# An audio tower layer on one core: node counts through a 32 by 93 matrix, the last expert unit inside the edge loop, chunk maxima by halving

**Profiler page.** How to read it: one execution, slowest core, us unless ns; L and a number is a source line. 1 busy time by engine, 2 the same in 40 slices (tenths; PEclk the granted TensorE clock), 3 DMA queues, 4 the chain that set the end, 5 groups by cost and what they waited for, 6 DMA issues and landing times.

```text
span 780.3 us, 7469 instructions
## 1 busy us (share of the span) xinstructions
PE 495.0 (63%) x2384; PEld 361.4 (46%) x2384; DVE 563.4 (72%) x1351; ACT 185.9 (24%) x246; POOL 242.5 (31%) x238
## 2 busy tenths in 40 slices
PE   1999960005779579878588746868783140489964
PEld 1666720004669457566473423424451020478854
DVE  5978879999759487888775698796808949613353
ACT  0221310001240231404022214214020100154663
POOL 1000000887777205200006888677730000000000
PEclk9999965556695759988867566756755665689986
DMA  4330040000000000000001000001010000000001
GB/s 150 90 117 1 1 172 13 1 0 1 0 1 2 1 1 1 1 2 1 0 1 21 7 6 6 5 6 6 5 5 0 0 0 0 1 1 0 0 1 39
DMA packets 21299, 13.03 MB, mean 17 GB/s; under 512 B 16024, under 2 KB 17942, under 8 KB 21008
## 3 DMA queue, kind: packets, MB, share of 16 engines
q1 hardware_dynamic: 14848, 9.47, 4.1%
q0 software_dynamic: 6144, 1.04, 2.1%
q10 hardware_dynamic: 272, 2.10, 0.7%
HBM read 11.50 MB, written 1.10 MB: 16 GB/s over the span
## 4 chain that ended last, share of the span: by engine, by line
PE 41%; DVE 39%; ACT 6%; issue 5%; DVEq 5%; POOL 2%; DMA 2%; ACTq 0%; SPq 0%; POOLq 0%
PE ps L1471 8%; PE ps L1677 6%; DVE eroom L1281 5%; PE ps L1717 4%; DVE tok L1084 4%; PE ps L1658 3%; DVE eroom L1288 3%; DVE room L997 2%; PE ps L1604 2%; PE ps L1507 2%; POOL gs L590 2%; PE ps L1490 2%; PE ps L1554 2%; PE ps L1491 2%; DVE eroom L1078 1%
## 5 line engine op out<-in xcount | busy, mean ns | idle before, releaser
L590 POOL DMA_INDIRECT gs<-src_table,sidx x96 | 121.3, 1264 | 101.3 <-DMA src_table<-tok 72.6
L571 POOL DMA_INDIRECT routed<-kint,posi x96 | 113.2, 1180 | 30.4 <-issue 30.4
L1471 PE MATMUL ps<-ident,tok 124*64 124x124 f32 (+1 forms) x168 | 29.1, 358 | 138.4 <-DVE tok L1058 121.6
L1677 PE MATMUL ps<-eroom,ident 124*124 124x480 f32 x96 | 54.2, 732 | 70.0 <-DVE eroom L1288 70.0
L1471 PEld LDWEIGHTS ps<-ident,tok 124*64 124x64 f32 (+1 forms) x168 | 28.2, 208 | 139.4 <-issue 88.8
L1677 PEld LDWEIGHTS ps<-eroom,ident 124*124 124x124 f32 x96 | 22.9, 246 | 103.7 <-DVE eroom L1288 77.0
L558 POOL TENSOR_TENSOR nop<-nop 1x1 f32<-1x1 f32 x5 | 1.1, 215 | 188.1 <-DMA routed<-zfill 115.8
L1649 PE MATMUL ps<-tok,w 64*128 (+1 forms) x48 | 40.4, 1018 | 4.9 <-ACT big L680 4.9
L1084 DVE TENSOR_SCALAR tok<-iota_p,p_d 128x124 bf16<-128x124 bf16 x256 | 43.3, 274 | 0.0
L1131 DVE TENSOR_REDUCE nm<-ps 124x1 f32<-124x744 f32 x24 | 22.4, 934 | 28.6 <-PE ps L1585 18.0
L1084 DVE TENSOR_SCALAR room<-iota_p,p_d 128x124 bf16<-128x124 bf16 x256 | 42.7, 268 | 0.1
(11 more groups left out here) (398 smaller groups left out, 1085.9 us busy)
## 6 DMA issues: line engine op xcount, KB each, us to landing
big<-in_x_dram SPq DMA_DIRECT2D x2, 1728.0 KB, 10.1
ebuf<-in_L_ffn_edge_index_dram ACTq DMA_DIRECT2D x1, 2048.0 KB, 8.4
tok<-in_x_dram SPq DMA_DIRECT2D x1, 1728.0 KB, 7.6
routed<-kint,posi POOLq DMA_INDIRECT x96
gs<-src_table,sidx POOLq DMA_INDIRECT x96, 2.8
tok<-in_x_dram SPq DMA_DIRECT2D x1, 1440.0 KB
tok<-in_x_dram SPq DMA_DIRECT2D x6, 125.0 KB
out_dram<-h SPq DMA_DIRECT2D x4, 168.0 KB
```

Source lines behind the costliest of these rows:

```text
L571: nc.gpsimd.indirect_dma_start(routed, bass.IndirectOffsetOnAxis(posi[:, j:j + 1], 0), kint[:, j:j + 1], None).then_inc(sent, 16)
L590: nc.gpsimd.indirect_dma_start(gs[:, k, j, :], None, src_table, bass.IndirectOffsetOnAxis(sidx[:, k, j:j + 1], 0)).then_inc(g_in[k], 16)
L1471: return mm(out_, in_, ident[0:n, 0:n], start=True, stop=True)
L1677: ins = mm(ps[0:P, 6 + k, 0:AU], ident[0:P, 0:P], vr[:, s, :], start=(s == 0), stop=(s == SC // 2 - 1))
```

**Starting point.**

- median of 3 runs: 783.5 us
- profiled execution: 782.06 us, span 780.3 us, mean granted TensorE clock 0.735 of full
- VectorE busy: 563.4 us (72%)
- TensorE busy: 495.0 us (63%)
- ScalarE busy: 185.9 us (24%)
- GpSimd busy: 242.5 us (31%)
- one-hot columns, L1084: 512 instructions, 43.3 + 42.7 us busy
- gathers, L590: 96 instructions, 121.3 us busy

**Reference program.**

```
h = _L0_tok_ref(x, ...)                               # window attention
h = h + _L0_attn_ref(_layernorm(h), ...)              # softmax attention, 4 batches
h = h + _L0_ffn_ref(_layernorm(h), ..., edge_index)   # graph attention and experts
h = h + _L1_attn_ref(_layernorm(h), q_weight)
h = h + _L1_ffn_ref(_layernorm(h), weight, bias)

# inside _L0_ffn_ref
h = (x_flat @ W_gat).reshape(M, HEADS, NUM_EXPERTS)
src = concatenate([edge_index[0], loops]); dst = concatenate([edge_index[1], loops])
e = leaky_relu(a_src[src] + a_dst[dst], 0.2)
e_max = segment_max(e, dst); ee = exp(e - e_max[dst])
alpha = ee / (segment_sum(ee, dst)[dst] + 1e-16)
agg = segment_sum(h[src] * alpha[:, :, None], dst).reshape(M, HEADS * NUM_EXPERTS) + b_gat
scores = _layernorm(agg, ln_gamma, ln_beta).reshape(M, HEADS, NUM_EXPERTS).mean(1)
topk_s, topk_i = top_k(scores, 2); w = softmax(topk_s)
for ei in range(NUM_EXPERTS):
    out = out + g[..., None] * (gelu(x @ W1[ei] + b1[ei]) @ W2[ei] + b2[ei])
```

**Change tried.** The two digits of a destination are split another way (32 values by 93 instead of 24 by 124 in a 32 by 124 grid), so that the second digit's one-hot has 93 columns. It is made by one comparison of 16 columns at a time, in which a float32 row of numbers and the digits are both broadcast, instead of one instruction per column. The counts now come out as a 32 by 93 matrix, are stored to memory and read back as 124 by 24. The last expert unit moves from its place between the two parts of the edge loop into the second part, its PE half around the first `sums`, its ACT half behind the first `weights`. The largest score of a chunk's 16 edges is found by four element-wise maxima of halves instead of one strided reduction.

```
+    DP, DN = 32, 93
+    DW = 93
...
+            sp.wait_ge(csum_ready, 1)
+            sp.dma_start(bass.AP(counted.tensor, 0, [[DN, DP], [1, DN]]), csum[:, :]).then_inc(counts_stored, 16)
+            sp.wait_ge(counts_stored, 16)
+            sp.dma_start(ccnt[:, :], counted[:, :]).then_inc(counts_in, 16)
...
# ScalarE
-            experts(0, 2 * PAIRS + 1)
             with act.Fori(PAIRS, n_chunks2) as i:
-                for k in range(2):
-                    weights(i, k)
+                weights(i, 0)
+                experts_at(i + (PAIRS + 1), 0, 4 * (2 * PAIRS + 1))
+                weights(i, 1)
...
# VectorE, digits of a destination
-                nearest(p, nodes, 1.0 / U, 0.5 / U - 0.5)
-                V.scalar_tensor_tensor(u, p, float(-U), nodes, ALU.mult, ALU.add)
+                nearest(u, nodes, 1.0 / DN, 0.5 / DN - 0.5)
+                V.scalar_tensor_tensor(p, u, float(-DN), nodes, ALU.mult, ALU.add)
...
+            def hots(oh, iota, digit, c, first, last):
+                n, w = last - first, iota.shape[1]
+                return V.tensor_tensor(oh[c % 2][:, first:last, :], iota[:, :].unsqueeze(1).to_broadcast([128, n, w]),
+                                       digit[:, HC * c + first:HC * c + last].to_broadcast([128, n, w]), ALU.is_equal)
...
             def node_hots(c, first, last):
-                for n in range(first, last):
-                    ins = V.tensor_scalar(ohb[c % 2][:, n, :], iota_p[:, :], p_d[:, HC * c + n:HC * c + n + 1], None, ALU.is_equal)
+                for n in range(first, last, 16):
+                    ins = hots(ohb, iota_n, p_d, c, n, min(n + 16, last))
                 return ins
...
# VectorE, after the count
             dve.wait_ge(crow_ps, 1)
-            V.tensor_copy(crow[:, :], ps[0:P, 1, 0:TW])
-            V.tensor_copy(ccnt[:, :], ps[0:P, 2, 0:U]).then_inc(crow_in, 1)
+            V.tensor_copy(csum[:, :], ps[0:DP, 2, 0:DN]).then_inc(csum_ready, 1)
+            V.tensor_copy(crow[:, :], ps[0:P, 1, 0:TW]).then_inc(crow_in, 1)
...
+            dve.wait_ge(counts_in, 16)
             V.tensor_scalar(su[:, 0, :], ccnt[:, :], 0.5, -BIG, ALU.is_lt, ALU.mult)
...
# VectorE, in each chunk
-                V.tensor_reduce(cm[:, :, :], D0.rearrange("p s q u -> p q u s"), AX.X, ALU.max)
+                V.tensor_tensor(tops[:, 0:8], D0[:, 0:8], D0[:, 8:16], ALU.max)
                 V.tensor_tensor(D1, D0, ad[:, :, :].unsqueeze(1).to_broadcast([P, SC, H, U]), ALU.add)
                 dve.drain()
+                V.tensor_tensor(tops[:, 0:4], tops[:, 0:4], tops[:, 4:8], ALU.max)
+                V.scalar_tensor_tensor(D0, D1, 0.2, D1, ALU.mult, ALU.max)
+                dve.drain()
+                V.tensor_tensor(tops[:, 0:2], tops[:, 0:2], tops[:, 2:4], ALU.max)
+                dve.drain()
+                V.tensor_tensor(cm[:, :, :], tops[:, 0], tops[:, 1], ALU.max)
+                dve.drain()
                 V.tensor_tensor(Mx[:, :, :], Mx[:, :, :], cm[:, :, :], ALU.max)
-                V.scalar_tensor_tensor(D0, D1, 0.2, D1, ALU.mult, ALU.max)
...
# TensorE
-            hist = ps[:, 7, 0:4 * P]
+            hist = ps[:, 7, 0:4 * DW]
...
-            mm(ps[0:P, 2, 0:U], hist_sb[:, :], digit_of[:, :], start=True, stop=True)
+            mm(ps[0:DP, 2, 0:DN], digit_of[:, :], hist_sb[:, :], start=True, stop=True)
...
-            hidden(0, 2 * PAIRS + 1)
-            experts(0, 2 * PAIRS + 1)
             with pe.Fori(PAIRS, n_chunks2) as i:
-                for k in range(2):
-                    sums(i, k)
+                hidden(0, 2 * PAIRS + 1)
+                sums(i, 0)
+                experts(i + (PAIRS + 1), 0)
+                sums(i, 1)
```

More of the change, by code:

```diff
@@ L82, in audio_tower @@
     BIG = 1.0e38
-    DP = 32
+    DP, DN = 32, 93
+    assert DP * DN == P * U
+    DW = 93
     HC = 128
@@ L90, in audio_tower @@
     routed = nc.dram_tensor("routed", (ROUTED, 1), I32, kind="Internal").ap()
+    counted = nc.dram_tensor("counted", (P, U), F32, kind="Internal").ap()
     routed_chunks = bass.AP(routed.tensor, 0, [[CHUNK, NE // SC], [SC, 128], [1, SC]])
@@ L108, in audio_tower @@
         iota_b = sb("iota_b", [128, DP])
-        iota_p = sb("iota_p", [128, P], BF16)
+        iota_n = sb("iota_n", [128, DW])
         b2r = sb("b2r", [33, E * C], F32R)
@@ L240, in audio_tower @@
         oha = [eroom[:, o0:o0 + DP * HC // 2].bitcast(BF16).rearrange("p (c v) -> p c v", v=DP) for o0 in (LEFT, SC * AU - DP * HC // 2)]
-        ohb = [a.rearrange("p (c v) -> p c v", v=P) for a in (tok[:, :].bitcast(BF16), room[:, 0:HC * P])]
+        ohb = [a[:, 0:HC * DW].rearrange("p (c v) -> p c v", v=DW) for a in (tok[:, :].bitcast(BF16), room)]
         roomf = room[:, :].bitcast(F32)
@@ L255, in audio_tower @@
         other = roomf[0:P, 2 * SC * HU:2 * SC * HU + SC * U].rearrange("p (s u) -> p s u", s=SC)
+        o0 = 2 * SC * HU + SC * U
+        tops = roomf[0:P, o0:o0 + SC // 2 * HU].rearrange("p (s q u) -> p s q u", s=SC // 2, u=U)
         vr = eroom[0:P, :].rearrange("p (s a) -> p s a", s=SC)
-        hist_sb = sb("hist_sb", [128, P])
-        digit_of = sb("digit_of", [128, U])
+        hist_sb = sb("hist_sb", [128, DN])
+        digit_of = sb("digit_of", [128, DP])
+        csum = sb("csum", [DP, DN])
         ccnt = sb("ccnt", [P, U])
@@ L295, in audio_tower @@
         o0 = 2 * EC
-        chb = eroom[:, o0:o0 + BR * P // 2].bitcast(BF16).rearrange("p (s o) -> p s o", s=BR)
-        o0 += BR * P // 2
+        chb = eroom[:, o0:o0 + BR * DW // 2].bitcast(BF16).rearrange("p (s o) -> p s o", s=BR)
+        o0 += BR * DW // 2
         cha = eroom[:, o0:o0 + BR * DP // 2].bitcast(BF16).rearrange("p (s o) -> p s o", s=BR)
@@ L350, in audio_tower @@
         crow_in = sem("crow_in")
+        csum_ready = sem("csum_ready")
+        counts_stored = sem("counts_stored")
+        counts_in = sem("counts_in")
         hid_ps = sem("hid_ps")
@@ L374, in audio_tower @@
         hist_ev = sem("hist_ev")
-        ccnt_ps = sem("ccnt_ps")
         row_in = [sem("row_in0"), sem("row_in1")]
@@ L529, in _ @@
             nc.gpsimd.memset(nop[:, :], 0.0)
-            nc.gpsimd.memset(hist_sb[:, :], 0.0)
             nc.gpsimd.memset(zfill[:, :], 0).then_inc(zf_ready, 1)
@@ L547, in _ @@
                            allow_small_or_imprecise_dtypes=True)
-            nc.gpsimd.iota(iota_p[:, :], pattern=[[1, P]], base=0, channel_multiplier=0,
+            nc.gpsimd.iota(iota_n[:, :], pattern=[[1, DW]], base=0, channel_multiplier=0,
                            allow_small_or_imprecise_dtypes=True)
@@ L673, in _, with experts_at @@
             transposed(1, yT)
-            def experts(unit, at):
+            def experts_at(unit, at, g0):
                 for e in range(E):
@@ L679, in experts @@
                     act.wait_ge(ex_ps, 2 * unit + (2 * at + t + 1))
-                    nc.scalar.copy(Oe[:, bass.ds(4 * unit + (4 * at + 2 * t), 2), :, :].rearrange("p g e c -> p (g e c)"),
+                    nc.scalar.copy(Oe[:, bass.ds(g0 + 2 * t, 2), :, :].rearrange("p g e c -> p (g e c)"),
                                    ps[0:P, 4 + t, 0:2 * E * C]).then_inc(ex_ev, 1)
+            def experts(unit, at):
+                experts_at(unit, at, 4 * unit + 4 * at)
             act.wait_ge(self_arg, 1)
@@ L865, in _ @@
             dve.wait_ge(w_in, 16 * N_W)
-            V.tensor_tensor(digit_of[:, :], ident[:, 0:U], ident[:, DP:DP + U], ALU.add)
+            V.tensor_tensor(digit_of[:, :], ident[:, 0:DP], ident[:, DP:2 * DP], ALU.add)
             dve.drain()
             for j in range(2, 4):
-                V.tensor_tensor(digit_of[:, :], digit_of[:, :], ident[:, DP * j:DP * j + U], ALU.add)
+                V.tensor_tensor(digit_of[:, :], digit_of[:, :], ident[:, DP * j:DP * j + DP], ALU.add)
                 dve.drain()
@@ L1073, in plane_digits @@
                 dve.drain()
+            def hots(oh, iota, digit, c, first, last):
+                n, w = last - first, iota.shape[1]
+                return V.tensor_tensor(oh[c % 2][:, first:last, :], iota[:, :].unsqueeze(1).to_broadcast([128, n, w]),
+                                       digit[:, HC * c + first:HC * c + last].to_broadcast([128, n, w]), ALU.is_equal)
             def group_hots(c):
[L1076 to L1080, removed]
+                for n in range(0, HC, 32):
+                    hots(oha, iota_b, u_d, c, n, n + 32)
             def node_hots(c, first, last):
-                for n in range(first, last):
-                    ins = V.tensor_scalar(ohb[c % 2][:, n, :], iota_p[:, :], p_d[:, HC * c + n:HC * c + n + 1], None, ALU.is_equal)
+                for n in range(first, last, 16):
+                    ins = hots(ohb, iota_n, p_d, c, n, min(n + 16, last))
                 return ins
@@ L1091, in left_block @@
                 dve.drain()
-                V.tensor_scalar(lp[:, :], lp[:, :], 1.0, None, ALU.add)
-                dve.drain()
                 dve.wait_ge(left_used, i + 1)
@@ L1096, in left_block @@
```

(17 more changed lines are left out.)

**Outcome.** The edit saved 3.7% of the run time.

The changed kernel takes 752.6 us (median of 4 runs, 747.95 to 758.60), against 782.0 us for the kernel before on the same chips: a ratio of 0.963, 95% interval 0.9548 to 0.9712. That is 29 us less, with an interval of some 6 us either way. The profiled execution took 747.95 us, the quickest of the four, and so shows a little more than the median does.

A forecast was written before the change was run, and what follows sets the result against it. VectorE was taken to bound two attention-stage batch passages, TensorE two others, and VectorE to wait for ScalarE's weights in the edge loop. Sum: 783.5 - 13 - 12 - 0.5, about 758 us; range 749 to 768 us.

The forecast's parts named there:

- the count in the attention stage: Attention stage: 5 us on each of two passages VectorE bounds, 1.7 us on each of two TensorE bounds; 13 us saved.
- the expert unit: Edge loop: moved behind the fifth chunk's weights, the last unit returns 17 us; the sixth chunk gives some 5 away; net 12.
- the halving: Halving reads about as many elements as the reduction and mostly fills VectorE's waiting time for ScalarE: 0.5 us saved.
- The columns at the two passages where VectorE bounds: Attention-stage batch passages: blocks of 16 columns cost about 1.68 us, 0.105 us each; 5 us saved at each passage.
- the two passages where TensorE bounds: Attention-stage batch passages: the count streams 372 columns for 496, 6.86 us becoming 5.1; 1.7 us saved at each.
- The counts' way through memory: Before the first edge chunk: two transfers of 2 to 3 us each, off the path; VectorE waited 6.23 us for gathered rows.
- The narrower count of TensorE: Attention stage: TensorE's count streams 372 columns for 496, so 6.86 us becomes 5.1.
- The way to the other side: Attention stage: TensorE, with less work, gets its lower clock more often; some 42 us lost, about 800 us; slower: chance 0.02.

**Why the prediction was right, and which term was mis-sized.**

The prediction was 758 us, and 752.6 us were measured. Its sum was 13 us from the count in the attention stage, 12 us from the expert unit and half a microsecond from the halving; the runs give about 15, 13 and 0.

**The main cause.** Two parts make up the 29 us. Moving the last expert unit behind the fifth chunk's weights gained 13 us by itself (the kernel before with only that: 768.4 us, ratio 0.9833). The new count gained about 15 us more (with the old count and all else changed: 772.6 us, ratio 0.9823 against 0.963), and what carries that is that VectorE makes its one-hot columns in blocks, 47 instructions instead of 512. With one instruction for each column again, 94 wide, the kernel took 766.7 us (ratio 0.981, interval 0.975 to 0.987); with blocks of columns as wide as the old ones, 124, it took 752.7 us (0.9577, interval 0.9515 to 0.9639), like the changed kernel. So the narrower column showed no gain in the whole.

**The expert unit: mechanism and size right.** The step was that ScalarE has one unit less to end ahead of the fifth chunk's weights, that 17 us come back there, and that the sixth chunk gives some 5 back. The wait for the fifth chunk's weights fell from 23.11 to 7.73 us and that for the sixth grew from 1.16 to 5.50, which is 11.0 us net. In the kernel before with the unit alone moved they were 4.96 and 5.51, 13.8 us net; in the changed kernel with the unit alone put back, 22.79 and 1.16.

**The columns at the two passages where VectorE bounds: right in size, at one of them in part for another reason.** The step was that 16 columns of 93 cost 1.68 us, 0.105 us each, that TensorE waits for VectorE at two of the passages from one batch to the next, and that cheaper columns save 5 us at each. A column costs 7.01 / 68 = 0.103 us. The stretch from the first maximum of one batch to that of the next became 6.0 us shorter from the first to the second batch and 6.8 from the third to the fourth. At the first of these VectorE works up to the maximum with no stop, and the gain follows the time of a column: 3.7 us with blocks of 124-wide columns (0.135 us each), 1.6 us with single 94-wide ones (0.158 us). At the other the prediction put VectorE's lateness of 3.5 us down to its 68 columns, and passed over a stop of 3.33 us just ahead of them that no engine ended. All four traces with single columns have a stop of 2.8 to 4.0 us ahead of or among these columns, and none of those with blocks has one; the 124-wide blocks gained 6.3 us of the 6.8 there. So it is partly luck that 5 us was near.

**The mis-sized terms: the two passages where TensorE bounds.** The prediction gave each 1.7 us, for the shorter count alone. From the second batch to the third 6.2 us came. In the fourth batch nothing can be seen: its stretch was 34.88 us before, and 30.71, 37.88 and 35.86 us in the changed kernel, in the one with the unit put back and in the one with 124-wide blocks. One term was too small and the other did not show, so that the sum of 13 came as near to 15 as it did is luck in part.

For the second batch the prediction read VectorE's cost as time per column and passed over its stand of 10.22 us there, idle with its scores ready. That stand is found in all four traces with 512 single-column instructions (before, the unit alone moved, the old count, and 94-wide single columns), 9.05 to 10.32 us long, each time with one load of instructions beside it that took 10.2 to 10.6 us. In the traces of the changed kernel, of the unit put back and of the 124-wide blocks neither that load nor that stand of VectorE is found. In the passage to the fourth batch the 94-wide single columns lost 8.9 us against the changed kernel (41.29 for 32.42 us); 4 of these are a stop of VectorE and TensorE together beside another load, and behind it TensorE was granted half its clock where it had the full one before. The 124-wide blocks lost 0.5 us there (32.94), though they give back about half of the time that the 93-wide ones save on columns: 9.21 us for 68, against 7.01 and, before, 11.13.

How many of the 15 us are stops and how many are shorter work on VectorE was not separated to the microsecond, and the stretches are of single executions. That the loads cause the stands is read from their coming and going together, and was not shown by itself: the load beside the 10.22 us ended some 3.6 us before VectorE went on, and the stops of about 3 us in the passage to the fourth batch have no load beside them in three of the four traces. Nor was it tried whether it is the number of instructions or their kind that counts, since a block compares a float32 row by another operation than a single column does.

The Trainium skill, Runtime: NRT & Kernel Launch, section Instruction fetch mechanics, says that a sequencer streams its instructions block by block and that crossing a block boundary is mostly hidden. This case's traces do not agree as far as the stands are the loads' doing: a load of 0.01 MB took 10.5 us, and VectorE stood still for 10.22 us beside it, while the four loads of the same queue between 350 and 450 us took some 0.4 us each.

**The other steps held.** The counts' way through memory was put off the path: VectorE waited 4.94 us for them, its wait for the gathered rows shrank from 6.23 to 3.78 us, and the stretch from the last quotient to the first chunk is 53.04 us before and after. The narrower count of TensorE was given 1.7 us a batch (6.86 to 5.1; it measured 5.24), but in the whole its worth could not be told from nothing: with TensorE streaming 496 columns again the ratio was 0.9669 against 0.963, each within the other's interval, 3 us apart. The halving was given 0.5 us, and nothing can be measured: 0.9823 with it, 0.9833 without, both with the unit moved. The way to the other side, a lower clock with less work on TensorE, did not come: its mean granted clock was 0.744 of full against 0.735.

**What stays open.** By the ratios, putting the unit back loses 18 us, with some 7 either way, and moving it alone gains 13, with some 4, so the two may not differ. In the profiled executions the edge loop accounts for 10.5 of the 17.8 us that putting it back cost; the rest lies in the fourth batch (37.88 us against 30.71), where the unit has no part, and the changed kernel's profiled execution is its quickest. Stands occur with blocks too: ScalarE stood 5.8 us in the second batch of the changed kernel's trace, 5.9 with the unit put back and 4.5 with the 124-wide blocks, and with TensorE streaming 496 columns again VectorE stood 5.9 us in the second batch and 5.9 us ahead of the fourth after its scores were ready, all with no load on queue 14 beside them. What holds the engines there was not tried.

**What to carry to other kernels.**

An engine's time per instruction in the trace does not price a change in the number of its instructions: look for stands that no engine ends ("remote", "issue") beside a load on an instruction queue, since here such stands went away with fewer and larger instructions. Where a unit of side work stands between two rounds of a loop, see which engine must end it before the next round's step, and put it behind that step; count also what the later round then gives back. Read a passage's bound on both engines: once VectorE's 68 columns were 4 us quicker, TensorE was the one waited for, and the last 2.2 us of VectorE's speed (9.21 us for 7.01) were worth 0.5 us there.

**What the runs showed of the hardware.**

A single comparison from a bfloat16 row costs nearly the same for 94 elements (0.158 us) as for 124 (0.164 us), so by these two widths almost all of it is a cost per instruction. Blocks pay by the element: 1,024 elements take 1.16 us, columns of 93 took 0.103 us each and columns of 124 took 0.135 us each, all near 1.1 ns an element. The Trainium skill, VectorE: DVE Perf Modes, section on the TRN2 errata, says the same in general, that many small tiles pay a fixed cost each which one large tile pays once; the two widths agree with that.

In the kernel with 94-wide single columns TensorE, busy until then at a granted clock of 1.00 (2.4 GHz), stood idle for 3.71 us, and behind that it was granted 0.50 (1.2 GHz): 33 matmuls took 3.69 us before the stop and 39 took 8.21 us behind it, 0.11 and 0.21 us each.
